# Mixture fit: the score and moment products of each iteration laid out over the four 32-column quarters of TensorE's array

**Profiler page.** How to read it: one execution, slowest core, us unless ns; L and a number is a source line. 1 busy time by engine, 2 the same in 40 slices (tenths; PEclk the granted TensorE clock), 3 DMA queues, 4 the chain that set the end, 5 groups by cost and what they waited for, 6 DMA issues and landing times. The chain is left out here.

```text
span 3953.1 us, 68797 instructions
## 1 busy us (share of the span) xinstructions
PE 3294.6 (83%) x23728; PEld 2450.3 (62%) x23728; DVE 3017.8 (76%) x3492; ACT 1872.6 (47%) x4272; POOL 643.5 (16%) x325
## 2 busy tenths in 40 slices
PE   7999999989999467996665788888989887888877
PEld 3454544545545256774444687777878786877876
DVE  5999999999999732114332697988988797978877
ACT  4555555545555211221112355565665555555654
POOL 0000000000000000000000233333333333333333
PEclk9999999999999767997886899999999999999999
DMA  6556465564655303320002499999999999999998
GB/s 279 238 219 271 197 261 228 230 261 199 267 220 238 132 6 139 127 85 0 0 0 76 150 348 326 347 348 337 347 332 336 326 348 322 350 321 345 353 349 310
DMA packets 348926, 945.53 MB, mean 239 GB/s; under 512 B 25938, under 2 KB 58834, under 8 KB 329491
## 3 DMA queue, kind: packets, MB, share of 16 engines
q1 hardware_dynamic: 339346, 907.41, 62.0%
q0 software_dynamic: 9216, 33.56, 2.1%
HBM read 638.89 MB, written 301.99 MB: 238 GB/s over the span
## 5 line engine op out<-in xcount | busy, mean ns | idle before, releaser
L188 DVE SCALAR_TENSOR_TENSOR first_acc<-first_x,first_wd,first_acc 128x1024 f32<-128x1024 f32 (+1 forms) x1088 | 1297.9, 1273 | 57.7 <-ACT first_acc L213 47.1
L1168 PE MATMUL second_o<-second_right,second_left 128*128 128x128 f32 x8192 | 1107.3, 286 | 187.1 <-POOL second_left L960 123.0
L1168 PEld LDWEIGHTS second_o<-second_right,second_left 128*128 128x128 f32 x8192 | 1024.0, 200 | 240.6 <-issue 217.3
L960 POOL TENSOR_TENSOR second_left<-second_mid_copy,second_coef_rep 64x1024 f32<-64x1024 f32 x256 | 608.7, 2378 | 1974.7 <-ACT second_mid_copy L1274 1967.4
L1413 DVE SCALAR_TENSOR_TENSOR second_x<-second_o,second_shift,second_x 128x512 f32<-128x512 f32 x1024 | 734.4, 738 | 236.9 <-PE second_o L1168 233.4
L217 ACT ACTIVATE first_xT<-first_tp 128x512 f32<-128x512 f32 x1024 | 609.2, 598 | 534.6 <-PE first_tp L243 534.1
L243 PE MATMUL first_tp<-all_const,first_x 128*128 128x128 f32 x4096 | 679.4, 291 | 78.7 <-issue 43.6
L243 PEld LDWEIGHTS first_tp<-all_const,first_x 128*128 128x128 f32 x4096 | 442.2, 144 | 460.6 <-issue 447.5
L255 PE MATMUL first_freq<-first_xT,all_p 128*64 128x256 f32 x4096 | 667.3, 407 | 17.0 <-ACT first_xT L217 7.2
L1253 ACT ACTIVATE second_mid<-second_dd,all_inter 128x128 f32<-128x128 f32 x1024 | 327.1, 390 | 381.1 <-DVE second_mid L1395 370.2
L255 PEld LDWEIGHTS first_freq<-first_xT,all_p 128*64 128x64 f32 x4096 | 210.5, 136 | 192.7 <-issue 178.6
(11 more groups left out here) (216 smaller groups left out, 2468.2 us busy)
## 6 DMA issues: line engine op xcount, KB each, us to landing
second_x<-in_x SPq DMA_DIRECT2D x512, 512.0 KB, 7.6
out<-second_x SPq DMA_DIRECT2D x512, 512.0 KB, 5.7
first_x<-in_x SPq DMA_DIRECT2D x48, 4224.0 KB, 25.2
first_x<-in_x SPq DMA_DIRECT2D x16, 4096.0 KB
second_dd<-downsampled SPq DMA_DIRECT2D x112, 384.0 KB, 6.5
downsampled<-first_acc POOLq DMA_DIRECT2D x64, 512.0 KB, 11.6
average_xd<-downsampled SPq DMA_DIRECT2D x16, 2048.0 KB, 8.3
second_dd<-downsampled SPq DMA_DIRECT2D x16, 320.0 KB, 6.2
```

What stands on the lines that cost most here:

```text
L188: nc.vector.scalar_tensor_tensor(out=acc[c][:, :, left:], in0=tap_window(xt[c], (s, dh, dw), OUT1), scalar=wd[:, t, k:k + 1], in1=acc[c][: ...
L960: return eng.tensor_tensor(left[a][rows, odd:HALF:2, :, :].rearrange("p n (t s) g -> p n t s g", t=T), turned[rows, :, :, :].unsqueeze(3). ...
L1168: last = nc.tensor.matmul(ob[n][:, r, :], left[a][:, r, n, :], right[a][:, r, :], start=True, stop=True)
```

**Starting point.**

| | before |
|---|---|
| time, median of 3 (lowest to highest) | 3962.45 us (3957.73 to 3962.67) |
| the profiled execution: its own time / its span | 3954.77 us / 3953.1 us |
| PE busy, whole span | 3294.6 us (83%) |
| DVE busy, whole span | 3017.8 us (76%) |
| mixture fit, one iteration (start of L664's products to the next) | 2061.80 to 2089.11 us, 27.31 us |
| PE busy from 2050 to 2100 us | 35.67 us of 50 |
| granted TensorE clock from 2050 to 2100 us | 0.90 of full speed |

**Task.**

```python
B, K, N, EM_ITERS = 8, 8, 2, 10
...
def _gmm_fit(data):                      # data: (8, 4096, 8)
    b, P, k = data.shape
    ...
    for _ in range(EM_ITERS):
        diff2 = ((data[:, :, None, :] - mu[:, None, :, :]) ** 2 / var[:, None, :, :]).sum(-1)
        logdet = jnp.log(var).sum(-1)
        logp = -0.5 * (diff2 + logdet[:, None, :] + k * log2pi) + jnp.log(wts)[:, None, :]
        resp = jax.nn.softmax(logp, axis=2)
        Nk = resp.sum(1)
        mu = jnp.einsum('bpn,bpk->bnk', resp, data) / Nk[..., None]
        ex2 = jnp.einsum('bpn,bpk->bnk', resp, data ** 2) / Nk[..., None]
        var = jnp.maximum(ex2 - mu ** 2 + EPS, EPS)
        wts = Nk / P
    return (mu, var)
```

**Patch.** The scores' eight products now write four blocks of 32 PSUM rows, two products for each block: quarter j takes chunk j with the stationary columns [w, 0] and chunk 4 + j with [0, w]. The moments' 32 products write four blocks of 32 rows too, eight products for each; the stationary operand is two neighbouring tiles of `resp`, of which one belongs to the moving tile, so each block holds 16 wanted and 16 unwanted rows. All 128 rows are copied, and a product with the constant matrix `fold_mix` picks the wanted rows, adds the quarters and turns the result, where a transpose stood. `wide` shrinks from 1152 to 48 columns, and the clearing of `moment_rows` goes.

```diff
--- before.py
+++ after.py
@@ -26,7 +26,8 @@
 CONST_COLS = [("ident", P), ("ones", P), ("dw8", LOW), ("dh_e", H), ("dw_e", W), ("p_sum", 1),
               ("p_row", UV), ("sel_mu", P), ("sel_ex", P), ("mask_x", BN), ("mask_x2", BN),
               ("mask_term", BN), ("block", BN), ("block_k", B), ("is_x2", 1), ("is_x", 1),
-              ("own_rows", B * 2 * B), ("tie", K), ("before", K * K), ("pick0", T * K), ("rank", 1), ("fold", UV)]
+              ("own_rows", B * 2 * B), ("tie", K), ("before", K * K), ("pick0", T * K), ("rank", 1), ("fold", UV),
+              ("fold_mix", BN)]
 CONST_AT, CONST_N = {}, 0
 for _name, _width in CONST_COLS:
     CONST_AT[_name] = slice(CONST_N, CONST_N + _width)
@@ -588,7 +589,7 @@
                                         "lnw", "wb", "cs", "rs", "rn"))
 
 
-        wide = sc.sb("wide", [P, CHUNKS_E * (P + BN)])
+        wide = sc.sb("wide", [P, 3 * BN])
         moment_rows = sc.sb("moment_rows", [P, P])
         by_chunk = sc.sb("by_chunk", [P, 512])
 
@@ -660,11 +661,13 @@
                 with pe.Fori(0, ITERS) as i:
                     parameters(pe, i)
                     pe.wait_ge(weights, i + 1)
-                    for r in range(CHUNKS_E):
-                        last = nc.tensor.matmul(tp[0][:, :, :].rearrange("p j k -> p (j k)"),
-                                                wide[:, r * P:(r + 1) * P],
-                                                ft[:, 4 * r:4 * r + 4, :].rearrange("p n k -> p (n k)"),
-                                                start=r == 0, stop=r == CHUNKS_E - 1)
+                    for h in range(2):
+                        for j in range(4):
+                            r = 4 * h + j
+                            last = nc.tensor.matmul(
+                                tp[0][32 * j:32 * j + 32, :, :].rearrange("p j k -> p (j k)"),
+                                wide[:, (1 - h) * BN:(3 - h) * BN],
+                                ft[:, 4 * r:4 * r + 4, :].rearrange("p n k -> p (n k)"), start=h == 0, stop=h == 1)
                     last.then_inc(by_chunk_made, 1)
                     pe.wait_ge(terms, i + 1)
                     nc.tensor.matmul(c_ps[:, 0:BN], k("ones"), term[:, :], start=True, stop=True).then_inc(logs, 1)
@@ -674,14 +677,20 @@
                                                    k("ident"))
                     last.then_inc(scores, 1)
                     pe.wait_ge(resps, i + 1)
-                    for n in range(NT):
-                        last = nc.tensor.matmul(c_ps[0:BN, 0:P], resp[:, n % 4 * CHUNKS_E + n // 4, :],
-                                                feat[:, n, :], start=n == 0, stop=n == NT - 1)
+                    for n in range(NT // 4):
+                        for g in range(4):
+                            h, j, jj = g // 2, 2 * (n // 4) + g % 2, n % 4
+                            pair = jj * CHUNKS_E + 2 * j
+                            last = nc.tensor.matmul(c_ps[32 * g:32 * g + 32, 0:P],
+                                                    resp[:, pair:pair + 2, :].rearrange("p h c -> p (h c)"),
+                                                    feat[:, (4 * h + j) * 4 + jj, :],
+                                                    start=n == 0, stop=n == NT // 4 - 1)
                     last.then_inc(rows_made, 1)
                     pe.wait_ge(resps_summed, i + 1)
                     nc.tensor.matmul(n_ps[:, 0:BN], k("ones"), rs[:, :], start=True, stop=True).then_inc(masses, 1)
                     pe.wait_ge(rows_copied, i + 1)
-                    nc.tensor.transpose(m_ps[:, 0:P], moment_rows[:, :], k("ident")).then_inc(moments, 1)
+                    nc.tensor.matmul(m_ps[:, 0:BN], moment_rows[:, :], k("fold_mix"),
+                                     start=True, stop=True).then_inc(moments, 1)
                 parameters(pe, ITERS)
                 pe.wait_ge(y_made, 1)
                 for t in range(T):
@@ -705,8 +714,7 @@
                     act.wait_ge(shifted, i + 1)
                     nc.scalar.activation(logit[:, :, :], logit[:, :, :], ACT.Exp).then_inc(exped, 1)
                     act.wait_ge(rows_made, i + 1)
-                    nc.scalar.activation(moment_rows[0:BN, :], c_ps[0:BN, 0:P], ACT.Copy
-                                         ).then_inc(rows_copied, 1)
+                    nc.scalar.activation(moment_rows[:, :], c_ps[:, 0:P], ACT.Copy).then_inc(rows_copied, 1)
                 act.wait_ge(sig_in, 1)
                 nc.scalar.activation(ye[:, :], yb[:, :], ACT.Exp, scale=-1.0).then_inc(sig, 1)
 
@@ -762,7 +770,6 @@
                                                     var_c[:, 0:1].broadcast_to([P, B]), ALU.add))
                 ch.link(nc.vector.memset(wb[:, :], 1.0 / N))
                 ch.link(nc.vector.memset(wide[:, :], 0.0))
-                ch.link(nc.vector.memset(moment_rows[:, :], 0.0))
                 dve.sem_inc(ready, 1)
                 first = ch.n
                 lv = logit[:, :, :].rearrange("p n (b c) -> p n b c", c=N)
@@ -775,10 +782,7 @@
 
                     nc.vector.tensor_tensor(w1[:, :], mu_x[:, :], iv[:, :], ALU.mult)
                     ch.link(nc.vector.tensor_tensor(w2[:, :], iv[:, :], k("mask_x2"), ALU.mult))
-                    nc.vector.tensor_tensor(
-                        wide[:, :].rearrange("p (r c) -> p r c", c=P + BN)[:, :, 0:BN],
-                        w1[:, :].unsqueeze(1).broadcast_to([P, CHUNKS_E, BN]),
-                        w2[:, :].unsqueeze(1).broadcast_to([P, CHUNKS_E, BN]), ALU.add).then_inc(weights, 1)
+                    nc.vector.tensor_tensor(wide[:, BN:2 * BN], w1[:, :], w2[:, :], ALU.add).then_inc(weights, 1)
                     ch.link(nc.vector.tensor_tensor(quad[:, :], mu2[:, :], iv[:, :], ALU.mult))
                     dve.wait_ge(act_chain, i + 1)
                     ch.link(nc.vector.tensor_tensor(quad[:, :], quad[:, :], lnv[:, :], ALU.add))
@@ -1558,6 +1562,7 @@
         "is_x2": (rf == 1)[:, None], "tie": np.tile(np.arange(K, 0, -1), (P, 1)),
         "before": np.tile((np.arange(K)[None, :] < np.arange(K)[:, None]).reshape(1, -1), (P, 1)),
         "fold": row[:, None] % UV == np.arange(UV)[None, :],
+        "fold_mix": row[:, None] % 32 == 16 * (row[:, None] // UV) + np.arange(BN)[None, :],
         "pick0": (row[:, None, None] + P * np.arange(T)[None, :, None] == picks[None, None, :]).reshape(P, T * K),
         "dw8": d, "dh_e": np.concatenate([np.repeat(d.T, LOW, 0)] * 2), "dw_e": np.concatenate([d.T] * (P // LOW)),
         "p_sum": np.concatenate([p_sum.reshape(UV, 1) / HW, np.ones((P - UV, 1))]),
```

**Predicted.** The prediction took the mixture fit as one chain with no second stream of work beside it; its terms summed to 5.3 us an iteration, 53 us in all, so about 3910 us, 8 times in 10 between 3880 and 3935.

**Outcome.** The edit saved 2.5% of the run time.

| | before | after |
|---|---|---|
| time, median of 4 runs each, on the same chip | 3960.09 us | 3862.66 us (3857.49 to 3867.13) |
| ratio, 95% interval | | 0.9751 [0.9715, 0.9786] |
| span of the profiled execution | 3953.1 us | 3861.8 us |
| mixture fit, first scores' product to the coefficients | 1841.51 to 2120.88 us, 279.4 us | 1843.80 to 2031.56 us, 187.8 us |
| ten times the scores / ten times the moments, PE busy | 73.0 / 92.9 us | 35.5 / 35.1 us |

The kernel is 97.4 us faster (2.5%). In the profile the fit is 91.6 us shorter and the whole span 91.3 us, so the gain lies in the fit.

The account below looks back on a forecast made before the run.

Parts of the forecast that it names:

- one serial chain: Mixture fit: no second stream of work beside the chain, so what its products save is saved in full, ten times.
- The reading of the first pass as three streams: First pass: four 256-column instructions in two column halves take 0.58 us, not 0.86, near three quarters, so overlap is partial.
- The rule made of it: Scores: only a product's second instruction runs beside the next product's first; 9 x 0.43 = 3.9 us instead of 7.13.
- The moments' term: Moments: if weight loads follow one another, pace falls from 0.14 to about 0.107 us, 2.2 us less an iteration.
- The scores' term: Scores: a product costs one instruction's time, not two; 3.9 us, which is 3.1 us less an iteration.
- the strongest way to the other side: Scores: quarters don't overlap and TensorE gets half its clock; 7 us longer each time, 4032 us.
- The small terms: Each iteration: narrower write of the weights saves about 0.1 us against 0.29; fold costs about 0.1 us more than the transpose.
- the full overlap of the scores at the high clock: Scores, a case in the range: four streams of 0.43 us, 1.7 us, giving 3888 us.

**Why the prediction was wrong.**

The kernel went from 3960.09 to 3862.66 us, ratio 0.9751 [0.9715, 0.9786]. The forecast was 3910 us with a range of 3880 to 3935: the right direction, about half of the gain, outside the range.

**The main cause of the measured outcome** is that the products of four quarters of the array's columns run fully side by side. The scores' 16 PE instructions take the time of 4 streams and the moments' 64 that of 16, weight loads included; a stream is the time for the moving columns of one instruction to pass once. Over the ten iterations the scores fell from 73.0 to 35.5 us and the moments from 92.9 to 35.1 us of PE time; the fit is 91.6 us shorter of the 97.4 us. With the moments' products all sent to one quarter, and the narrow weights and the folding product kept, the moments took 93.0 us again and the kernel 3918.97 us. With the scores as before and the moments in quarters it was 3921.56 us, with the moments as before and the scores in quarters 3910.43 us.

**That the fit is one serial chain and what its products save is saved in full** was right: the two stages save 95.3 us, the smaller products lose 7.5 us, and shorter waits give back 3.8, which makes the 91.6 us. The Trainium skill says in "TensorEngine Tiling (Array Packing)", Key Properties, that tiles operate independently and that different ones can do weight loads and matmuls in parallel. The trace agrees: four at once, and, in a kernel with idle products put into TensorE's waits, 64 loads and 64 matmuls in 1.95 us at full clock.

**The reading of the first pass as three streams** was the first step that failed. Four instructions of 256 columns in two halves took 0.58 us to the next transposes, that is 2.7 streams of 0.21 us (half of the 0.43 us for 512 columns), or 0.67 of the 0.86 us for four; the prediction called it near three quarters and took from it that only neighbouring products overlap. The windows of the kernel before, of that line alone, show how many were under way:

```profile
700.00:700.10 0.10, 0.07 (x2) 1.00 5.20 1014
700.20:700.30 0.10, 0.10 (x3) 1.00 0.87 169
700.30:700.40 0.10, 0.10 (x4) 1.00 0.00 0
```

Two ran from the start, and the other two followed together at 700.29 and 700.30 us. They were two streams with a pause behind each: 0.27 us to the second pair, 0.31 us from there to the 128-column transposes, of which 0.21 is the stream. The Trainium skill says in "TensorEngine Tiling (Array Packing)", Key Properties, that a change of tiling mode drains TensorE. A pause of some 0.1 us at that change fits it, but no run here isolates it. A group's time was read where single start times were to be had.

**The rule made of it, that instructions go in order and a product's second instruction holds up the next product**, gave 9 streams for the scores. The first half is true of one quarter only. The two instructions of a product do follow each other, but while the second waits for its quarter, products of other quarters go ahead. With the scores' loops exchanged, so that four instructions in a row go to one quarter, the ten scores stages took 35.0 us, against 35.5 in the kernel after. With sixteen in a row the ten moments stages took 79.6 us, and with four in a row 34.8. So about four instructions of a quarter, the running one included, are under way or waiting while later ones pass. A strict order is also what the Trainium skill states for matmuls, in "TensorE: Matmul & The Clock Gate", Part 3, The mechanism: they start and end in program order, a strict FIFO. The trace of the exchanged loops differs: four instructions start within 0.05 us, and as those of one quarter start a stream apart, the last three must belong to the other quarters and start ahead of three earlier ones of the first. The measurement decides.

**The moments' term, 2.2 us an iteration, was mis-sized most**: it measured 5.8 us, and over ten iterations that is 36 of the 44 us by which the forecast fell short. What failed is the assumption that weight loads follow one another and set the pace. The old pace of 0.14 us was read as one set by weight loads of 97 ns. It was a mean of two clocks: 20 instructions started in the first 4.2 us at a granted clock of 0.50, the other 44 in the last 5.0 us at 1.00, that is streams of 0.213 and then 0.109 us, with loads hidden behind them. The 0.107 us that it put in their place has no row behind it and is nearly the full-clock stream without any overlap: 64 of 0.109 us are 7.0 us. The prediction's own rule for the scores, one stream for each product and one more, would have given 33 streams and about 3.6 us here (an estimate); it was not applied to the moments. What came was 16 streams, at mostly half clock 3.2 to 3.6 us. With idle products that kept TensorE busy, 64 loads and matmuls passed in 1.95 us, so loads of different quarters don't follow one another. The windows view of the kernel before, with its clock column, showed the two paces.

**The scores' term, 3.1 us an iteration, was nearly right (3.75 us) for a wrong reason.** It counted 9 streams at 2.4 GHz, 3.9 us; they were 4 streams at 1.2 GHz, 3.2 to 3.6 us. That the two errors cancelled was luck. At 2.4 GHz the same products took 1.92 us.

**The clock** stood only in the strongest way to the other side, together with no overlap: 4032 us. The half about the clock came true; in the sum the clock had no term. The granted clock over the fit went from 0.87 to 0.62, and both long stages ran at about 0.50. The six smaller groups of products took 7.5 us more in ten iterations, where the sum had 1 us for the fold and nothing for the rest. What can be had back: with six idle products an iteration in TensorE's waits, the moments took 19.5 us in ten instead of 35.1, the scores 27.6 instead of 35.5, and the kernel 3841.59 us. With the moments alone in quarters, the unchanged scores rose from 73.0 to 88.5 us; with the scores alone in quarters, the unchanged moments did not (90.6 against 92.9). The Trainium skill says in "TensorE: Matmul & The Clock Gate", Part 1, What's actually happening, that the clock follows how busy TensorE has been of late. Five kernels agree in the main: TensorE was busy 53% of the fit at a mean clock of 0.62 (the kernel after), 63% at 0.73 (moments alone), 62% at 0.74 (scores alone), 67% at 0.87 (before), 77% at 0.93 (with idle products).

**The small terms** held: the write of the weights took 0.29 us before and 0.17 after, and the fold 0.46 us on average against the transpose's 0.33, part of it at the low clock.

**The range** went down to 3880 us. It had the full overlap of the scores at the high clock in it, but no case in which the moments overlap fully, though the same mechanism would do both.

**What to carry to other kernels.**

Narrow products spread evenly over four column quarters cost a quarter of their streams when no quarter gets more than about four PE instructions in a row (two fp32 products); runs of two and of four instructions were tried and cost the same, a run of sixteen lost most of it. Count streams, and price one at the clock of the stage after the change: a chain that leaves TensorE idle more often loses the high clock, here in the stages that were shortened, in the small products between, and in the scores when the moments before them were shortened. To tell what limits a group, look at single start times and the clock of its windows; a group's mean or its total fits several mechanisms.

**What the runs showed of the hardware.**

- Four instructions of 512 columns in four quarters started within 0.02 us and each round of four took 0.85 us at a granted clock of 0.50; 16 rounds of 128 columns took 1.95 us at 1.00, in the kernel with idle products.
- Starts were not in program order between quarters: about four instructions of a quarter are under way or waiting while later ones pass (35.0 and 34.8 us for ten stages with four in a row, 79.6 us with sixteen, against 35.5 and 35.1 in the kernel after).
- TensorE counted as busy through all of a stage with four quarters at work, and yet the clock stayed at 0.50 for most of those stages (64 instructions in 3.40 us). What brings it up was not tried beyond the one filler.
- Idle products made a kernel faster: 60 of 512 columns, 56.6 us of PE time that nobody reads, took 27.5 us off the fit of the profiled execution and 21 us off the median time.
